# Products for the row maxima of an attention layer: four heads at a time, and a new order of phases on every engine

## The chip, the core and the metric

The kernel runs on one core of a Trainium2 chip. A core has TensorE (matrix products, PE in the profile), VectorE (DVE), ScalarE (ACT), GpSimd (POOL) and SyncE (SP, here only for DMAs). Products land in PSUM, which has 8 banks of 128 x 512 float32 values. Times are microseconds of device time for one execution of the whole kernel; lower is better.

## The reference

The input is `x` of 16 x 512 x 256 float32 values (16 batches of 512 nodes) and an adjacency matrix of 512 x 512. Four graph layers follow each other, each with a residual and a layer norm, `x = layernorm(x + layer(x))`:

- Layer 0 is graph attention with one head: `softmax(leaky_relu(f_i + g_j) masked by adj)` times the node values.
- Layer 1 is attention with 8 heads of 32 values: `softmax(q k^T / sqrt(32) masked by adj) v`, then a projection.
- Layer 2 is a sum over neighbours, `adj @ (x W_j) + degree * (x W_i + b)`.
- Layer 3 is graph attention with 4 heads, an elu, an output head, an elu, a small feed-forward net and a layer norm of its own.

For each softmax the kernel subtracts a row maximum. In layer 1 the maximum comes from a cheap product of the upper parts of q and k, which is done once for the maxima and then again in full for the scores.

## The kernel before

Batches are worked on in a software pipeline. The work on a batch is cut into six streams: `pre` (layer 0, two batches ahead), `mid` (the end of layer 0, layers 1 and 2, one batch ahead), `second` (q, k and maxima of the second group of heads, one ahead), `back` and `att` (layer 3) and `tail` (the last norms, one batch behind). A stream is a row of phases, and one step of the kernel runs each phase once, each stream on its own batch; so the step is the period of the kernel, and there are 16 batches and three more steps for filling and emptying.

The order in which an engine takes the phases is written out by hand in `TURNS`, one list for each engine: `"b2 t m"` means two phases of `back`, one of `tail`, one of `mid`. Every engine runs its list strictly in order (`both`), and waits on semaphores where a phase needs another engine's result. A phase can be empty on an engine and then costs nothing. The names of phases used below:

- `h0`, `g0`, `fb0`, `ab0`: layer 0's values, its row of g, its rows of f (below, top), the sums with exponentials and cuts. `a0`: its attention product, `norm0` the norm behind it. `x1`, `x2`, `x3`, `ht`: transposes.
- `q`, `v`: products for layer 1. `mx g t p`: products for the row maxima of head group `g` (4 heads), tile of rows `t` (4 tiles), part `p`; `mr`: the maxima turned into rows. `st`: the scores in full, four heads. `pv`: weights times values; `on`: division. `w`: projection.
- `mj`, `mi`, `am`: layer 2. `norm1`, `norm2`: norms behind layers 1 and 2.
- `wh h`, `g3 h`, `fb h`, `ab h`, `a3 h t`, `ht h`: values, masks, sums and attention of head `h` of layer 3 (4 is the output head); `val`, `f`, `e`: the output head's values and the feed-forward net. `stats3`, `norm3`, `stats4`, `norm4`: the last two norms. In the text a34.0 is tile 0 of head 4, st0.1 tile 1 of group 0.

What matters for the change:

- `max_scores` (line 671) issues, for each head of a part, one product of 32 rows x 128 columns (line 676). Each head has a bank of its own. `AT_ONCE` gives the heads in a part; `row_maxima` (line 1179) on VectorE adds the mask and reduces each head's bank (line 1184), and after the last tile copies to `max_cols` (line 1191), which `max_to_rows` needs.
- A bank goes to the next product in the order of TensorE's list, always the one that has rested longest; the banks of `top`, `o` and `sum` are held for longer. `free` makes a product wait until the old content of its bank has been moved.
- `mask_rows` (line 1142) and `summed` (line 1163) on VectorE, `exps` on ScalarE and `cut` (line 516, on GpSimd, a product with the adjacency) make the weights of layers 0 and 3 one after the other. `root` (line 504, GpSimd) gives the reciprocal root that `norm` (line 1121) waits for; `norm` is four operations, one for each tile.
- In the elu of layer 3 (`elu_exp`, `elu`) VectorE and ScalarE take turns: the reciprocal, the exponential, the rest.
- SP walks through TensorE's list too: it loads `x_t` behind h01, `x` behind mi1, and stores `out` behind `norm4`; ScalarE's first elu of a batch waits for the store of the one before.
- In the first batch VectorE also makes constants, `dot` among them, which writes to `picked`, as `mask_rows` does.

Of the kernel before, what the change touches and what calls it, by code (L numbers as in the profile page):

```python
# [17 lines left out]
START_MAX = -3e38  # L18


AT_ONCE = {"mx": 2, "st": 4}
STREAMS = {"p": "pre", "m": "mid", "s": "second", "b": "back", "a": "att", "t": "tail"}
TURNS = {
# [12 lines left out]
}  # L36


# [27 lines left out]
def after(b, event):  # L66

    sem, n, step = event
    return sem, b * n + step
# [20 lines left out]
def gat_mix_program(nc, x, x_t, adj, adj_t, w0, a0, wq_t, bq, wk_t, bk, wv_t, bv, wo_t, bo, w2_t, b2, wh, ah, wout,  # L90
# [13 lines left out]
    with ExitStack() as ctx:  # L104
# [3 lines left out]
        def new_semaphore(name):  # L108
            return ctx.enter_context(nc.semaphore(name))
# [89 lines left out]
        def heads_of(kind, p):  # L199

            w = AT_ONCE[kind]
            return range(w * p, w * p + w)

        parts = {kind: range(HG // w) for kind, w in AT_ONCE.items()}

# [52 lines left out]
        for g in range(G1):  # L258
            s = "second" if g else "mid"
# [41 lines left out]
        def bank(key):  # L301
            return banks[place[key]]
# [4 lines left out]
        def filled(key):  # L307
            return full[place[key], stream_of[key]]

        def emptied(key):  # L310
            return drained[place[key], stream_of[key]]

        def product_of(key, batch=0):

            keys = in_turn[place[key], stream_of[key]]
            return filled(key), len(keys), batch * len(keys) + keys.index(key) + 1
# [31 lines left out]
        def stream_and_slope(idx):  # L348
            return ("a", SLOPE_0) if idx == 0 else ("b", SLOPE_3)

        def f_and_g(idx):

            if idx == 0:
                return [vals_0[:, :, H0 + 1 + i] for i in range(4)]
            if idx <= H3:
                return [vals_b[:, 0, :, F + 1 + i * H3 + idx - 1] for i in range(4)]
            return [vals_b[:, H3 % 2, :, F + 1 + i] for i in range(4)]
# [27 lines left out]
        dots = new_semaphore("dots")  # L385
# [637 lines left out]
        def _(dve):  # L1023
            def settled():
                dve.sem_inc(waits_taken, 1)

            taken, parted = [], []

            def dot(dst, m, a):
                if taken:  # L1030
# [111 lines left out]
            def mask_rows(b, idx):  # L1142
                s, slope = stream_and_slope(idx)
                key, r, f_c = ("g", idx), row[s], f_and_g(idx)[0]
                for t in range(T):
                    if t == 0:
                        dve.wait_ge(*after(b, product_of(key)))
                        settled()
                    elif t >= 2:
                        dve.wait_ge(*after(b, sig.value("masked_g_" + s, (idx, t - 2))))  # L1150
                        settled()
                    sem = emptied(key) if t == T - 1 else sig.raised("masked_g_" + s, (idx, t))
                    dve.tensor_tensor_reduce(picked[:, t % 2, :], bank(key)[:], edge_bias[:, t, :], 1.0,  # L1153
                                             START_MAX, ALU.add, ALU.max, r["g_max"][:, t:t + 1]).then_inc(sem, 1)
                dve.wait_ge(*after(b, moved(key)))
                dve.tensor_tensor(r["z_max"][:], r["g_max"][:], f_c, ALU.add).then_inc(sig.raised("z_max_" + s, idx), 1)
                dve.wait_ge(*after(b, sig.value("z_max_" + s, idx)))
                dve.scalar_tensor_tensor(r["m_max"][:], r["z_max"][:], slope, r["z_max"][:], ALU.mult, ALU.max)\
                   .then_inc(sig.raised("m_max_" + s, idx), 1)
                dve.wait_ge(*after(b, sig.value("m_max_" + s, idx)))  # L1160
                dve.tensor_tensor(top_f[:, idx, :], f_c, r["m_max"][:], ALU.subtract).then_inc(sig.raised("top_f_" + s, idx), 1)
# [268 lines left out]
```

## Time and profile before

| | |
|---|---|
| median of 3 runs | 2781.2 us (2779.53 to 2783.17) |
| the profiled execution | 2779.69 us, span of its profile 2777.9 us |
| TensorE busy | 2465.8 us (89%) |
| VectorE busy | 2018.4 us (73%) |
| ScalarE busy | 1068.8 us (38%) |
| GpSimd busy | 768.0 us (28%) |
| mean granted clock of TensorE | 0.953 of full speed |

Busy time is the union of an engine's instructions; the span is from the first to the last. A wait is an idle stretch of an engine, put down to the instruction that released it.

### The profile page before, as it was taken

The numbers are of one execution on the slowest core, as the hardware profiler recorded it, in microseconds if no ns is written. First come the engines' busy times: TensorE is split into PE (matmuls) and PEld (weight loads), VectorE is DVE, ScalarE is ACT, GpSimd is POOL, SyncE is SP. The second block draws the span as 40 slices with busy tenths as digits, with TensorE's granted clock in tenths as the row PEclk, the third lists the DMA queues.
The fourth block names the chain that finished last, engine by engine and source line by source line (L and its number), as shares of the span: only waits on it lengthen the run. The fifth ranks groups of instructions, "written<-read, shape, count | busy, mean of one in ns | idle before, by whom it ended". The sixth has DMA issues, their size and how long they took to land.

```text
span 2777.9 us, 48989 instructions
## 1 busy us (share of the span) xinstructions
PE 2465.8 (89%) x18308; PEld 1852.9 (67%) x18308; DVE 2018.4 (73%) x5474; ACT 1068.8 (38%) x2017; POOL 768.0 (28%) x640
## 2 busy tenths in 40 slices
PE   5789899898989989899898989989898998989876
PEld 3376767667676766767677676766767677666764
DVE  4776776868778687776868777686877868777563
ACT  1234343343524334353443524334352433434331
POOL 1031413224132231413223132332413223141231
PEclk9789999999999999999999999999999999999988
DMA  6000000000000000000000000000000000000000
GB/s 176 9 8 9 8 17 8 16 2 16 9 8 16 8 9 9 16 9 9 16 1 16 9 8 17 8 9 9 16 9 8 16 1 16 2 16 2 1 9 8
DMA packets 30632, 38.92 MB, mean 14 GB/s; under 512 B 2624, under 2 KB 24000, under 8 KB 30400
## 3 DMA queue, kind: packets, MB, share of 16 engines
q1 hardware_dynamic: 30400, 35.79, 4.2%
q8 instruction: 150, 2.46, 0.4%
q14 instruction: 82, 0.67, 0.1%
HBM read 25.30 MB, written 8.39 MB: 12 GB/s over the span
## 4 chain that ended last, share of the span: by engine, by line
PE 62%; DVE 20%; issue 6%; POOL 6%; ACT 2%; DVEq 0%; POOLq 0%
PE bank L658 19%; PE bank L854 8%; PE bank L602 8%; PE bank L745 4%; PE bank L751 4%; PE bank L726 3%; PE bank L596 3%; POOL exp_b L519 3%; PE bank L676 3%; DVE picked L1153 2%; DVE h_sb L1124 2%; PE bank L628 2%; PE bank L789 2%; DVE exp_b L1171 2%; DVE xb L1124 2%
## 5 line engine op out<-in xcount | busy, mean ns | idle before, releaser
L519 POOL TENSOR_TENSOR exp_b<-exp_b,edge_t 128x512 int32<-128x512 int32 x320 | 404.7, 1290 | 1137.1 <-ACT exp_b L911 1137.1
L658 PE MATMUL bank<-vals_b,exp_b 128*128 128x257 f32 x2560 | 618.5, 390 | 17.6 <-POOL exp_b L519 17.5
L658 PEld LDWEIGHTS bank<-vals_b,exp_b 128*128 128x128 f32 x2560 | 474.0, 192 | 126.5 <-issue 35.7
L1184 DVE CUSTOM_DVE_ANT_0 bank<-bank,edge_bias 128x512 f32<-128x512 f32 x512 | 340.8, 719 | 63.5 <-PE bank L676 63.5
L1001 ACT ACTIVATE h_sb<-bank,rden_g_b 128x256 f32<-128x256 f32 x320 | 151.6, 474 | 527.9 <-DVE rden_g_b L1347 525.9
L945 ACT ACTIVATE exp_a<-bank 128x512 f32<-128x512 f32 x512 | 264.3, 603 | 179.5 <-PE bank L734 179.5
L911 ACT ACTIVATE exp_b<-exp_b,vals_b 128x512 f32<-128x512 f32 x320 | 218.2, 727 | 131.3 <-DVE exp_b L1171 131.3
L1153 DVE CUSTOM_DVE_ANT_0 picked<-bank,edge_bias 128x512 bf16<-128x512 f32 x384 | 242.0, 686 | 15.2 <-PE bank L628 11.1
L854 PE MATMUL bank<-wo_sb,ht_all 128*128 128x260 f32 x1024 | 230.7, 384 | 10.1 <-ACT ht_all L892 10.1
L1171 DVE SCALAR_TENSOR_TENSOR exp_b<-below_b,vals_b,bank 128x512 f32<-128x512 f32 x320 | 221.5, 742 | 16.8 <-PE bank L628 16.8
L1339 DVE TENSOR_SCALAR h_sb<-h_sb 128x256 f32<-128x256 f32 x320 | 99.7, 312 | 173.1 <-ACT h_sb L1001 173.1
L854 PEld LDWEIGHTS bank<-wo_sb,ht_all 128*128 128x128 f32 x1024 | 192.5, 190 | 40.2 <-issue 12.6
L602 PE MATMUL bank<-wh_hi,xu_hi 128*128 128x256 f32 (+1 forms) x512 | 163.7, 320 | 4.3 <-DVE xu_lo L1104 2.0
L892 ACT ACTIVATE vals_b<-bank 128x512 f32<-128x512 f32 (+2 forms) x224 | 104.0, 483 | 156.3 <-PE bank L602 112.7
L1342 DVE SCALAR_TENSOR_TENSOR h_sb<-bank,rden_g_b,h_sb 128x256 f32<-128x256 f32 x320 | 154.9, 484 | 11.3
L1235 DVE RECIPROCAL o_t<-bank 128x512 f32<-128x512 f32 x32 | 107.3, 3352 | 72.1 <-PE bank L751 72.1
L602 PE MATMUL bank<-wh_lo,xu_hi 128*128 128x256 f32 (+1 forms) x512 | 154.1, 301 | 0.0
L602 PE MATMUL bank<-wh_hi,xu_lo 128*128 128x256 f32 (+1 forms) x512 | 153.3, 299 | 0.0
L892 ACT ACTIVATE ht_all<-bank 128x512 f32<-128x512 f32 x160 | 92.2, 597 | 119.4 <-PE bank L596 118.8
L745 PE MATMUL bank<-exp_a,vals_a 128*32 128x512 f32 x1024 | 137.9, 609 | 0.0
L726 PE MATMUL bank<-qk 32*128 32x512 f32 x1536 | 132.2, 428 | 4.2 <-ACT exp_a L945 1.7
L751 PE MATMUL bank<-exp_a,vals 128*32 128x512 f32 x1024 | 134.7, 596 | 0.0
(174 smaller groups left out, 4557.6 us busy)
## 6 DMA issues: line engine op xcount, KB each, us to landing
x_t<-in_x_t SPq DMA_DIRECT2D x16, 512.0 KB, 3.7
xa<-in_x SPq DMA_DIRECT2D x16, 512.0 KB, 3.9
out<-h_sb SPq DMA_DIRECT2D x16, 512.0 KB, 2.9
edge_tiles<-xb SPq DMA_DIRECT2D x16, 128.0 KB, 5.7
exp_b<-in_adj SPq DMA_DIRECT2D x1, 1024.0 KB, 7.9
edge_t<-in_adj_t SPq DMA_DIRECT2D x1, 1024.0 KB, 10.1
wo_sb<-in_L_gnn_W_out SPq DMA_DIRECT2D x1, 1024.0 KB, 8.0
ht_all<-in_L_gnn_W_heads SPq DMA_DIRECT2D x8, 128.0 KB, 4.9
```

Source lines behind the costliest of these rows:

```text
L519: pool.tensor_tensor(high_exp(idx, j).bitcast(I32), high_exp(idx, j).bitcast(I32), edge_t[:, j, :], ALU.mult)\
L602: last = pe.matmul(dst, lhs[a](k), rhs[z](k), start=k == 0 and i == 0, stop=k == ks - 1 and i == 2)
L658: last = pe.matmul(bank(key)[:, i * width:(i + 1) * width], high_exp(idx, c)[:, t * P:(t + 1) * P], vals[:, c, 0:width], start=c == 0, sto ...
L726: pe.matmul(bank(("st", g, t, hh))[:], qk_of[g][k_part][at, t * P:(t + 1) * P], qk_of[g][q_part][at, :], start=i == 0, stop=False)
L745: last = pe.matmul(bank(("o", g))[at, :], vals_a[:, t, h * D1:(h + 1) * D1], exp1(g, t, hh), start=t == 0, stop=t == T - 1)
L751: last = pe.matmul(bank(("sum", g))[at, :], vals_0[:, 0, 0:1].to_broadcast([P, D1]), exp1(g, t, hh), start=t == 0, stop=t == T - 1)
L854: last = pe.matmul(bank(key)[:, 0:F + 4], ht_all[:, c, t * P:(t + 1) * P], wo3_sb[:, c, :], start=c == 0, stop=c == H3 * KF - 1)
L911: act.activation(high_exp(idx, j), high_exp(idx, j), ACT.Exp, bias=f_and_g(idx)[2][:, j:j + 1])\
L945: act.activation(exp1(g, t, hh), bank(key)[:], ACT.Exp, scale=SCALE1).then_inc(emptied(key), 1)
L1153: dve.tensor_tensor_reduce(picked[:, t % 2, :], bank(key)[:], edge_bias[:, t, :], 1.0, START_MAX, ALU.add, ALU.max, r["g_max"][:, t:t + 1] ...
L1171: dve.scalar_tensor_tensor(high_exp(idx, j), below_row(idx), f_and_g(idx)[3][:, j:j + 1], bank(("top", idx))[:], ALU.max, ALU.add)\
L1184: dve.tensor_tensor_reduce(bank(key)[:], bank(key)[:], edge_bias[:, t, :], 1.0, START_MAX, ALU.add, ALU.max, max_c[:, g, t, hh:hh + 1]).th ...
```

## The change

`AT_ONCE["mx"]` goes from 2 to 4. So a group's tile has one phase `mx` instead of two, with four products, each in a bank of its own; a step has 141 phases in each list instead of 149. All four lists of `TURNS` are new. On VectorE `dots_done` is added: ahead of the first reduction of `mask_rows` it waits until the dot products issued so far have ended, if there are new ones.

```
--- before.py
+++ after.py
@@ -18,21 +18,21 @@
 START_MAX = -3e38
 
 
-AT_ONCE = {"mx": 2, "st": 4}
+AT_ONCE = {"mx": 4, "st": 4}
 STREAMS = {"p": "pre", "m": "mid", "s": "second", "b": "back", "a": "att", "t": "tail"}
 TURNS = {
-    "tensor": ("b2 t m t m b4 m p m b2 t b5 m b2 m a b m2 b a m a b a m b2 s a m b m3 b a2 m a m a m s a t s m s p "
-           "a s m s m b s m2 b m b3 s2 m b a b2 s m a2 m a m b m a m b m b m a m2 a2 b m a2 b m a m a b m2 a p "
-           "a3 m a b p m b m2 p b2 m a4 m a b p a b m a m a p m p a2"),
-    "vector": ("b2 t m t m b m b5 m t p b3 m b t b3 m2 b3 a m a m a2 m b2 a s m3 a m2 b m a m a2 s a s m s m s m s "
-           "b2 s m b m3 b3 a s b a s m2 a m a b2 m s a m b a b p b m a b3 m a m3 a4 m a3 m a m2 a p m a b6 p m "
-           "p m p m a2 m a2 m a m2 a2 p a p m a2"),
-    "scalar": ("b3 t b t b3 m p b m b m3 b4 t m b2 a b m2 b m a2 b a2 m s m2 b2 m3 s b2 a2 s m a2 m a s m2 a p m b "
-           "m4 b s m s b s2 b2 a b2 s2 b a2 m a m b m a b m b2 m t m2 b m2 b m a2 m a3 p a m2 a2 m a4 b4 m b2 "
-           "p m4 a p a m a2 p m a4 p2 m a2"),
-    "gpsimd": ("b2 t a b t m b2 m2 b3 t b4 m b3 m a b m3 b m b m a m4 a m s b t p b a s m b m b m a b m s a2 s m "
-           "a2 m s m a p m3 a b s2 m b s a b2 a m a2 m s2 b m3 b a m2 b a2 p a b a b a2 m2 b2 m a b2 a2 m a m "
-           "a m b a2 b2 a2 b m2 a b m2 b a m p a p2 m2 a m p a p a"),
+    "tensor": ("t2 p b t b m2 b2 m2 b2 m b m b3 m b m2 b3 m2 s b p a4 m b2 m b3 a b s b a m b a s a3 m2 b m3 b4 s "
+           "m a s a b2 s m a m b a3 b m3 b m2 b m2 a2 b a2 b a m a p m a2 m3 a3 m a p b m2 b m t m2 a3 p a m b "
+           "m2 b2 a3 p a p2 a b a"),
+    "vector": ("t3 p b2 t b2 m3 b m b m b m b m b4 m2 b m b m2 b s a2 m a2 b3 a2 b2 s b m2 b2 a2 b s m a2 b3 m4 a "
+           "b s2 a m b2 m3 a b m a m a m a2 b m p b2 a b m b m a4 p m a m2 a m a2 m a2 b2 m b2 p m b m b m p m "
+           "a2 s a2 p m2 a p2 a2 m a3"),
+    "scalar": ("b2 t b t m b m b m p b m2 b2 m b m b t b5 s m s a m3 a p b m a2 m b a b5 a m b a2 b s a2 m4 b a m "
+           "b2 s b m2 b s a s b a p m a b a b a m b m3 b2 m3 b a m a m a m a t a4 m2 a2 m a2 b m2 b2 p m b3 p "
+           "a4 m2 a2 p2 m p a m a2 m a"),
+    "gpsimd": ("t s b t a3 m t a2 b a s a b3 a2 b s t a3 m2 b m3 b2 m b a b p b m2 b m a2 b a m b s b2 m5 b4 s b2 "
+           "m a p m a b m2 a b m b2 a m b2 m2 b s a2 m b2 m a b m a m b p a m a b a2 b m5 b2 a m2 b m b a2 b m "
+           "a2 p b m a m2 a p a m p3 m a2"),
 }
 
 
@@ -1024,7 +1024,12 @@
             def settled():
                 dve.sem_inc(waits_taken, 1)
 
-            taken, parted = [], []
+            taken, parted, waited = [], [], [0]
+
+            def dots_done():
+                if len(taken) > waited[0]:
+                    dve.wait_ge(dots, len(taken))
+                    waited[0] = len(taken)
 
             def dot(dst, m, a):
                 if taken:
@@ -1144,6 +1149,7 @@
                 key, r, f_c = ("g", idx), row[s], f_and_g(idx)[0]
                 for t in range(T):
                     if t == 0:
+                        dots_done()
                         dve.wait_ge(*after(b, product_of(key)))
                         settled()
                     elif t >= 2:
```

The new lists, written out around the places that matter:

- TensorE begins a step with `h00 x3.0 x3.1 a0.0 a0.1 wh0.0 to wh0.3 x1 g30 q0 fb0 v mx0.0 mx0.1 wh1.0 wh1.1 mx0.2 mx0.3 q1 g31 h01 a30.0 to a30.3 mr0 fb1 st0.0 ht0.0 wh2.0 mx1.0 wh2.1 ht0.1 st0.1 g32 a31.0`, and ends it with `val0 val1 val2 x2 val3 fb0(layer 0) g34 mj0 mj1 fb4 mi0 mi1 am0 a34.0 to a34.3 am1 ht4.0 ht4.1 f0 f1 e0 e1`. Before, it began with `x3.0 x3.1 a0.0 a0.1 wh0.0 to wh0.3 h00 g30 fb0 wh1.0 x1 wh1.1 g31 q0 a30.0 fb1 v`, with the maxima of group 0 spread among a30.1 to a30.3, q1 and wh2, and ended with `a34.3 am0 ht4.0 ht4.1 am1 f0 f1 e0 e1`.
- VectorE begins with `stats3 norm3 stats4 x3 norm4 a0 stats0 norm0`, the rounding of f and g behind wh0.3, `x1 g30 q0 ab0 mx0.0 to mx0.3 g31 q1 a30 ab1 mx1.0`. Before: `x3 stats3 a0.0 norm3 a0.1 stats0`, the rounding, `g30 norm0 stats4 ab0 x1 norm4 g31 q0 ab1.0 ab1.1`, then elu tiles of a30 and maxima in turns.
- GpSimd has, around the second root, `fb2-row, cut ab0.0 of layer 0, root 2, cuts 1 to 3`; before, `fb2-row, cuts 0 and 1, root 2, cuts 2 and 3`. The beta row is added behind root 4; before, ahead of root 0.
- ScalarE has `a30.0 a30.1 h01 mr0 a30.2 a30.3 st0.0 ab1.0 ht0.0 ab1.1 to ab1.3 wh2.0`.
- SP has `h01`, then `norm4`, then `mi1`; before, `norm4` came first.

## Rows read from the trace of the kernel before

**Rows 1.** The page, busy time of each engine, share of span and instructions.
```profile
PE 2465.8 (89%) x18308; PEld 1852.9 (67%) x18308; DVE 2018.4 (73%) x5474; ACT 1068.8 (38%) x2017; POOL 768.0 (28%) x640
```

**Rows 2.** The page, chain of work that ended last, by engine.
```profile
PE 62%; DVE 20%; issue 6%; POOL 6%; ACT 2%; DVEq 0%; POOLq 0%
```

**Rows 3.** Timeline of SP's queue: start us, us, stores of `out` (line 470).
```profile
349.03 0.39 SPq L470 DMA_DIRECT2D out<-h_sb  x1
...
2331.29 0.38 SPq L470 DMA_DIRECT2D out<-h_sb  x1
...
2497.58 277.38 SPq L470 DMA_DIRECT2D out<-h_sb  x3
```

**Rows 4.** Busy us in eleven steps, 514.2 to 2331.3: sum, then mean.
```profile
sum 1817.10, PE 1664.74 PEld 1256.51 DVE 1362.23 ACT 731.76 POOL 525.94; mean PE 151.34 PEld 114.23 DVE 123.84 ACT 66.52 POOL 47.81
```

**Rows 5.** Waits of TensorE, 345 to 2331: total us, times, longest us.
```profile
PE bank L628 <- DVE top_f L1161: 61.5, 25, 3.5
PE bank L628 <- DVE g_r L1129: 54.9, 24, 3.3
PE bank L873 <- ACT ht_all L892: 10.4, 12, 0.9
PE bank L658 <- POOL exp_b L519: 9.0, 24, 0.5
...
PE bank L854 <- ACT ht_all L892: 7.3, 12, 0.6
```

**Rows 6.** Chain of work at the seam, in time: start us, us, what.
```profile
1304.29 2.52 POOL h_sb L514 x2
1306.81 2.46 POOL exp_a L519 x2
1309.27 0.99 POOL rstd_a L507
```

**Rows 7.** Timeline of VectorE at the seam: start us, us, instruction, waits.
```profile
1310.36 3.29 DVE L1124 TENSOR_SCALAR xb<-o_t,mv_a,rstd_a 128x256 f32<-128x256 f32 x4 [0.98 <-POOL rstd_a L507]
...
1320.11 1.66 DVE L1374 SCALAR_TENSOR_TENSOR h_sb<-h_sb,mv_b,gamma_bc 128x256 f32<-128x256 f32 x4
1321.68 1.67 DVE L1380 SCALAR_TENSOR_TENSOR h_sb<-h_sb,rstd_b,xbb 128x256 f32<-128x256 f32 x4
...
1329.97 1.38 DVE L1124 TENSOR_SCALAR xa<-xa,mv_a,rstd_a 128x256 f32<-128x256 f32 x4
...
1337.00 4.59 DVE L1124 TENSOR_SCALAR h_sb<-h_sb,mv_b,rstd_b 128x256 f32<-128x256 f32 x4
...
1368.48 0.18 DVE L1191 CAST max_cols<-max_c 128x16 fp32r<-128x16 f32 x1 [0.23 <-DVE max_c L1184]
```

**Rows 8.** Timeline of TensorE around products for the maxima (L676).
```profile
1215.15 0.50 PE L676 MATMUL bank<-qk 32*128 32x512 f32 x2
1215.58 1.06 PE L745 MATMUL bank<-exp_a,vals_a 128*32 128x512 f32 x8
...
1226.42 0.51 PE L676 MATMUL bank<-qk 32*128 32x512 f32 x4
1226.85 1.07 PE L745 MATMUL bank<-exp_a,vals_a 128*32 128x512 f32 x8
...
1360.32 0.58 PE L676 MATMUL bank<-qk 32*128 32x512 f32 x3
...
1362.37 0.39 PE L602 MATMUL bank<-wh_hi,xu_hi 128*128 128x256 f32 x1 [0.16 <-DVE max_c L1184]
```

**Rows 9.** The page, the reduction to maxima: busy us, mean ns, idle before.
```profile
L1184 DVE CUSTOM_DVE_ANT_0 bank<-bank,edge_bias 128x512 f32<-128x512 f32 x512 | 340.8, 719 | 63.5 <-PE bank L676 63.5
```

**Rows 10.** Line 1124, normalising a tile for `h_sb`: duration ns min/median/max.
```profile
L1124 DVE TENSOR_SCALAR h_sb<-h_sb,mv_b,rstd_b x64: 407/1361/1385, 344.3 to 2774.1; 128x256 f32<-128x256 f32 x64
```

**Rows 11.** Timeline of TensorE: am1, and `top` ahead of `v`.
```profile
1303.90 2.12 PE L810 MATMUL bank<-qk,adj_t_r 128*128 128x256 f32 x16
...
1344.77 0.38 PE L628 MATMUL bank<-ident_b,top_f 128*128 128x128 bf16 x4 [3.46 <-DVE top_f L1161]
```

## The prediction, made before the changed kernel was run

> **What bounds the kernel now.** I read the busy line of the page first: TensorE is busy 89% of the span, VectorE 73% [rows 1]. The chain of work that ended last agrees: 62% TensorE, 20% VectorE [rows 2]. The stores on SP's queue give the rhythm: from 349.03 to 2331.29 us lie 12 steps of 165.2 us each; ahead of them 349 us of filling, behind them 447 us with the last whole step and the emptying [rows 3]. Over eleven such steps TensorE is busy 151.3 us of each, VectorE 123.8 [rows 4], so TensorE stands for 13.9 us per step.
>
> The waits of TensorE over the 12 steps say where: per step 5.1 us for `top_f`, 4.6 us for `g_r` of VectorE, 0.9 and 0.6 us for ScalarE's drains of `ht_all`, 0.75 us for GpSimd's cuts [rows 5]. Nearly all of it lies in one seam of the step: the end of one batch's last layer and the start of the next one's. There the chain runs GpSimd (fb2, two cuts, the root), then VectorE almost without a break [rows 6]. Call T the end of the transposes `ht` of the output head, 1303.90 (am1 starts there in the old order [rows 11]). `norm2` starts at 1310.36, T+6.5, and VectorE reaches `max_cols` of group 0 at 1368.48 [rows 7], T+64.8 at its end. Outside this seam TensorE is nearly never short of work. So two things count: work taken off TensorE, and when VectorE gets through the seam.
>
> **TensorE's part of the change.** A step has 16 pairs of products for the maxima and will have 8 fours. The price of a four can be read: where the old order sets two pairs back to back (`mx` 1.3.0 and 1.3.1), the four matmuls start at 1226.42 and the next work at 1226.85, 0.43 us; a lone pair takes the same, 1215.15 to 1215.58 [rows 8]. So heads 2 and 3 are free beside heads 0 and 1. By busy time line 676 takes 125.7 us, 7.9 us per step; eight fours of 0.50 us are 4.0. I take 3.9 us per step off TensorE, 147.4 us left. Upper bound 4.4 us (fours at 0.43 us). Lower bound 1.7: the old order has the pairs in 12 places, the new one has 8 fours, four places of 0.43 us less; the rest is a place of three pairs that took 2.05 us, 1360.32 to 1362.37 [rows 8], as it was held up by VectorE's drains, and such a hold could come back. VectorE does the same 512 reductions of 0.72 us, one each 0.65 us [rows 7, 9]: nothing is saved there, and nothing on ScalarE or GpSimd.
>
> The Trainium skill, TensorEngine Tiling (Array Packing), § PSUM Bottleneck, says that tiling speeds up TensorE and not the emptying of PSUM, which may become the bottleneck; it speaks against this change. By it the 16 heads of group 0 would cost their 10.4 us of drains wherever nothing else is ready. The next part shows how far that holds here.
>
> **The order of phases, up to `max_cols`.** I worked through the new orders from T with the durations of the rows and the bank that each phase inherits (the banks go round in order of use, so each phase waits for what was drained about eight fills ago). VectorE's list in the seam is nearly the same set of work as before (the norms 2, 3, 4 and 0, the sums, two rounds of row masks, 16 maxima, four elu tiles, eight sums of rows), 58.3 us in the old trace. Differences:
> - Start: GpSimd does one cut ahead of root 2 and not two: 1.25 us earlier, T+5.2 [rows 6].
> - `norm2`: the three other cuts now run beside it, not two. It took 3.2 us (four tiles); a blocked tile costs about 1.3 us, a free one 0.33 (`norm0`, four tiles in 1.30 [rows 7]). Three blocked: 4.3 us, 1.1 more.
> - `norm4`: it took 4.5 us beside a run of cuts [rows 7]. It now runs beside the two additions of beta: two blocked tiles, 3.2 us, 1.3 less. If all are blocked 5.4, if none 1.3.
> - `norm0` follows `stats0` at once and waits for root 0: 1.1 us more (the root takes 0.99 [rows 6]). Before, the masks hid it.
> - Small gaps after `stats0` and in the rounding, 0.7 us, and waits for banks and products among the maxima, 1.9 us, go away, since 16 maxima now run in two blocks of eight; one blocked elu tile, 0.35 us.
> - ScalarE's list has the drain of `mr0` ahead of elu 2 and 3 of the first head, and TensorE issues `mr0` after the fourth `a30`. VectorE comes to elu 2 at T+56 and finds mr0 drained, and so ScalarE free, at T+57.5; with the elu's own 0.5 us behind it I take 1.7 us more.
> Sum: +1.1 -1.3 +1.1 -0.7 -1.9 -0.35 +1.7 = -0.35. VectorE is through at T+5.2+57.9 = T+63.1, 1.6 us earlier than before.
>
> The price of the blocked tiles comes from the rows: line 1124 took 407 ns at its least and 1361 ns at the median for `h_sb`, where GpSimd runs beside it [rows 10]. The Trainium skill, SBUF — State Buffer, § the shared port pair, calls the pair an exclusive lock held for the whole instruction. The trace agrees (1361 ns is about one GpSimd operation more), and by the rule as by the rows norm4 beside two additions has two blocked tiles.
>
> **TensorE in the same stretch.** It will stand more, not less, at first. VectorE ends norm2 at T+9.5, e0 and e1 at 12.3, then come `stats3` 0.5, `norm3` 3.2 [rows 7], `stats4` 1.8 and only then x3's low parts, 1.2: T+19.0. TensorE has f (1.2 wait and 3.6), e (0.9 and 3.7), h00, x3 and a0 (5.4) and is there at T+14.8: `wh0` waits 4.2 us and ends at T+22.1. VectorE goes on with norm4 3.2, a0 3.6, stats0 0.55 and root 0's 1.1: the first tile of norm0 is there near T+27.7, so `x1` waits 5.6 us. The first eight maxima fill all eight banks, and `wh1` and the second eight follow VectorE's drains. In exchange the 3.5 us wait for `top_f` ahead of `v` [rows 11] goes, since q0 or h01 and four `a30` now lie between masks and `top`. `f0` comes right behind `ht` and waits 1.2 us for ScalarE, as am1 has moved ahead of T. When VectorE is through, TensorE has in hand, against before: a31.0, a31.1 (3.7 us) not yet done; h01, mr0, st0.0 and the first four of group 1 done (3.4); am1 (2.0) done ahead of T; the maxima 1.9 cheaper. Before it had passed 64.8 - 10.9 idle = 53.9 us of its 151.3; now 53.9 - 3.7 - 2.0 + 3.4 - 1.9 = 49.7 of 147.4. It then comes to st0.1, whose second bank held wh2.0. ScalarE drains that one behind elu 3 (T+59.4), four exponentials of st0.0 (2.4 us), four of ab1 (2.9), ht0.0 (0.6) and itself (0.6): T+65.9.
>
> From there TensorE sets the pace in both. Left: 147.4 - 49.7 = 97.7 us. Idle behind it: 3.0 us before; now fb0 (1.2 us) lies between the last `val` and `g34`, and am0 ahead of a34.0, which leaves about 1.1. Step: 65.9 + 97.7 + 1.1 = 164.7 us against 64.8 + 97.4 + 3.0 = 165.2. So nearly the whole 3.9 us is given back in the seam, and 0.5 us per step stays.
>
> **What else moves.** SP: the store of `out` now stands behind the load of x_t, so behind h01, about T+48, and no longer right behind `norm4`. ScalarE's first elu of the next batch waits for it; the store lands 3 us after issue, T+51, and VectorE comes to that elu at T+53: no cost, with 1 to 2 us to spare. The x load waits for mi1 as before. `dots_done` adds a wait in the first batch alone, on the engine's own finished work: under 1 us. The last step runs without the middle of the next batch, bound by latency: `g32` and its masks now run under a31, which I estimate at 4.5 us saved, and `fb1` behind four a30 at 1.5 us lost.
>
> **Sum.** The profiled execution took 2779.7 us (span 2777.9); 14 steps x 0.5 = 7 us, and 3 us in the last: 2770 us. The median of the runs, 2781.2, is 1.5 above the profiled one, which I leave inside the range.
>
> **Rivals.**
> - Slower: VectorE comes through the seam later. Norm2 and norm4 blocked on all tiles (5.4 us each, +1.1 and +2.2) make a step of 168.0, 2.8 more than before: x14 = 39, so 2818. It decides from 0.6 us per step on. The same sign has the eight banks: if the maxima of group 1 (1.2 and 1.3, with 5.2 us of drains over 4.1 us of other work) hold TensorE 1 to 2 us more per step, 2790. For it: the seam has VectorE without a gap. Against: 1.6 us in hand.
> - The saving stays: if the stand on TensorE is as long as before, 3.9 x 16 = 62 us, 2718. For it: TensorE is the bound for 100 us of each step. Against: the waits for `norm0` and x3 above.
> - No change: the 0.5 us is lost on one more wait: 2780. A measurement of this kernel tells about 0.2% (5.6 us) from nothing.
> - That fours cost as two pairs is excluded by the row of four.
>
> **Numbers.** Forecast 2770 (its own range 2750 to 2774) 0.37; the saving stays 0.13; no change 0.14; slower 0.36. So faster by over 0.2% 0.50, within 0.14, slower 0.36. The range reaches to 2715 and 2815.
>
> **What would show it.** Line 676 at about 4 us per step and TensorE's busy time at 147 to 148; a wait before x1 of 4 us or more, one for xu_lo before wh0; no long wait for `top_f`; `max_cols` of group 0 about 63 us behind T; norm4 between 1.3 and 5.4 us. I am wrong if the stand of TensorE per step is under 14 us, or over 19.

## The result, and the profile after

The changed kernel took 2754.1 us (median of 4 runs, 2752.33 to 2755.2), the kernel before 2780.36 on the same chip: ratio 0.9903, 95% interval 0.9886 to 0.992. Forecast were 2770 us and the range 2715 to 2815. The profiled execution has a span of 2750.5 us, 27.4 less than before, and a mean granted clock of 0.956 (0.953 before). Busy times of the page and the reduction to maxima, against [rows 1, 9]:

```profile
PE 2431.5 (88%) x18308; PEld 1852.3 (67%) x18308; DVE 1981.7 (72%) x5474; ACT 1079.0 (39%) x2017; POOL 762.8 (28%) x640
...
L1190 DVE CUSTOM_DVE_ANT_0 bank<-bank,edge_bias 128x512 f32<-128x512 f32 x512 | 335.7, 728 | 50.6 <-PE bank L676 50.4
```

TensorE has 34 us less work and the span is 27 us shorter: its share hardly moves. VectorE makes the same 512 reductions at the same price (728 ns).

The rhythm stands in SP's queue. The store now goes out right behind another DMA, so the loads of `xa` (line 465 here) are the cleaner marks. Start and duration in us:

```profile
154.59 0.37 SPq L465 DMA_DIRECT2D xa<-in_x  x1
...
298.75 0.37 SPq L465 DMA_DIRECT2D xa<-in_x  x1
...
1342.85 0.37 SPq L458 DMA_DIRECT2D x_t<-in_x_t  x1
1343.26 0.47 SPq L470 DMA_DIRECT2D out<-h_sb  x1
...
2428.27 0.37 SPq L465 DMA_DIRECT2D xa<-in_x  x1
2460.56 287.03 SPq L470 DMA_DIRECT2D out<-h_sb  x3
```

From 298.75 to 2428.27 are 13 steps of 163.81 us. Before, the same marks stood at 153.44, 307.47 and 2456.09: 165.28 per step. So the 27.4 us come apart like this: 13 steps x 1.47 = 19.1; the stretch between the first two marks 144.16 against 154.03 = 9.9; ahead of it +1.15, behind the last mark 322.2 against 321.8, +0.4. Ten steps of the changed kernel, busy us summed and then their mean, against [rows 4]:

```profile
sum 1638.60, PE 1495.28 PEld 1146.26 DVE 1218.39 ACT 672.26 POOL 474.53; mean PE 149.53 PEld 114.63 DVE 121.84 ACT 67.23 POOL 47.45
```

TensorE works 149.5 us per step (151.3 before) and stands 14.3 (13.9). Line 676 alone takes 5.4 us per step, 7.75 before, both over ten steps: of these 2.3 us, 1.8 show in TensorE's busy time. Its stand hardly grew, but it moved. The waits of TensorE between 345 and 2310 us (total us, times, longest), against [rows 5]:

```profile
PE bank L602 <- DVE xu_lo L1109: 52.0, 12, 4.3
PE bank L596 <- DVE xa L1129: 38.1, 12, 3.4
PE bank L726 <- DVE h_sb L1348: 13.3, 12, 1.4
PE bank L873 <- ACT ht_all L892: 10.5, 12, 0.9
...
PE bank L676 <- DVE max_c L1190: 6.5, 22, 0.4
PE bank L628 <- DVE g_r L1134: 4.8, 12, 0.4
```

The waits for `top_f` and `g_r` are gone (9.7 us per step before, 0.4 now). In their place stand `wh0` for x3's low parts (4.3), `x1` for norm0 (3.2) and st0.0 for the bank of the first elu tile (1.1). All lie in the seam. One seam in VectorE's timeline, against [rows 7]; T, the end of `ht`, is 1292.46 here:

```profile
1297.67 4.15 DVE L1129 TENSOR_SCALAR xb<-o_t,mv_a,rstd_a 128x256 f32<-128x256 f32 x4 [2.21 <-POOL rstd_a L507]
...
1310.02 1.28 DVE L1109 TENSOR_TENSOR xu_lo<-bank,xu_hi 128x512 fp32r<-128x512 f32 x2
1311.24 3.29 DVE L1129 TENSOR_SCALAR h_sb<-h_sb,mv_b,rstd_b 128x256 f32<-128x256 f32 x4
...
1319.81 1.38 DVE L1129 TENSOR_SCALAR xa<-xa,mv_a,rstd_a 128x256 f32<-128x256 f32 x4 [1.13 <-POOL rstd_a L507]
...
1342.49 0.18 DVE L1197 CAST max_cols<-max_c 128x16 fp32r<-128x16 f32 x1 [0.19 <-issue]
...
1349.00 0.29 DVE L1345 TENSOR_SCALAR h_sb<-h_sb 128x256 f32<-128x256 f32 x1 [1.80 <-ACT h_sb L1001]
```

norm2 starts at T+5.2 (forecast T+5.2) and takes 4.1 us (4.3); x3's low parts end at T+18.8 (T+19.0); norm4 takes 3.2 us (3.2), both from their start to the next operation's; norm0 starts at T+27.35 (its first tile was forecast ready near T+27.7). The last line was not forecast: VectorE stands 1.8 us at the first elu (0.54 before), because ScalarE stands there for the store. GpSimd beside it:

```profile
1292.85 2.50 POOL L514 TENSOR_TENSOR h_sb<-h_sb,fb_bc 128x512 f32<-128x512 f32 x2 [8.91 <-PE bank L596]
1295.31 1.27 POOL L519 TENSOR_TENSOR exp_a<-exp_a,edge_t 128x512 int32<-128x512 int32 x1
1296.53 1.02 POOL L507 TENSOR_TENSOR rstd_a<-var_eps_a,neg_half 128x4 f32<-128x4 f32 x1
1297.52 3.82 POOL L519 TENSOR_TENSOR exp_a<-exp_a,edge_t 128x512 int32<-128x512 int32 x3
...
1311.17 2.56 POOL L514 TENSOR_TENSOR xbb<-xb,beta_bc 128x512 f32<-128x512 f32 x2
```

The three cuts from 1297.52 lie under norm2, the two beta additions from 1311.17 under norm4: three tiles and two tiles that take a GpSimd operation more each. The root that norm2 waits for stands behind the `fb2` row and one cut. And TensorE, against [rows 8]:

```profile
1311.45 0.36 PE L602 MATMUL bank<-wh_hi,xu_hi 128*128 128x272 f32 x1 [4.33 <-DVE xu_lo L1109]
...
1320.37 2.21 PE L596 MATMUL bank<-ident_r,xa 128*128 128x128 f32 x8 [3.10 <-DVE xa L1129]
...
1330.85 1.37 PE L676 MATMUL bank<-qk 32*128 32x512 f32 x7
1332.63 0.49 PE L676 MATMUL bank<-qk 32*128 32x512 f32 x1 [0.41 <-DVE max_c L1190]
...
1336.31 0.71 PE L676 MATMUL bank<-qk 32*128 32x512 f32 x4
1337.17 0.83 PE L676 MATMUL bank<-qk 32*128 32x512 f32 x4 [0.15 <-DVE max_c L1190]
```

A four of group 0 takes 0.7 to 0.8 us here and not 0.5: its heads wait inside the four for banks that VectorE is still draining.

### The profile page after: what moved, and what is told of

Read it like the earlier page. It is cut to its first block and busy times, and to the rows that moved or that the text cites. A ratio compares the mean times of both kernels' runs of the same rounds, so it can differ in the third digit from the quotient of the medians.

```text
span 2750.5 us, 48975 instructions
## 1 busy us (share of the span) xinstructions
PE 2431.5 (88%) x18308; PEld 1852.3 (67%) x18308; DVE 1981.7 (72%) x5474; ACT 1079.0 (39%) x2017; POOL 762.8 (28%) x640
## 5 line engine op out<-in xcount | busy, mean ns | idle before, releaser
L658 PE MATMUL bank<-vals_b,exp_b 128*128 128x257 f32 x2560 | 586.6, 384 | 6.2 <-POOL exp_b L519 6.0
L1159 DVE CUSTOM_DVE_ANT_0 picked<-bank,edge_bias 128x512 bf16<-128x512 f32 x384 | 241.9, 687 | 29.3 <-PE bank L628 25.4
L602 PEld LDWEIGHTS bank<-wh_hi,xu_hi 128*128 128x128 f32 x512 | 106.2, 207 | 98.0 <-issue 74.6
L507 POOL TENSOR_TENSOR rstd_a<-var_eps_a,neg_half 128x4 f32<-128x4 f32 x48 | 48.9, 1018 | 418.1 <-DVE var_eps_a L1124 418.1
L602 PE MATMUL bank<-wh_lo,xu_hi 128*128 128x256 f32 (+1 forms) x512 | 155.9, 305 | 0.0
L726 PE MATMUL bank<-qk 32*128 32x512 f32 x1536 | 126.2, 429 | 24.9 <-DVE h_sb L1348 13.9
L745 PE MATMUL bank<-exp_a,vals_a 128*32 128x512 f32 x1024 | 146.4, 611 | 1.8 <-DVE max_c L1190 1.8
```

Source lines behind the costliest of these rows:

```text
L602: last = pe.matmul(dst, lhs[a](k), rhs[z](k), start=k == 0 and i == 0, stop=k == ks - 1 and i == 2)
L658: last = pe.matmul(bank(key)[:, i * width:(i + 1) * width], high_exp(idx, c)[:, t * P:(t + 1) * P], vals[:, c, 0:width], start=c == 0, sto ...
L745: last = pe.matmul(bank(("o", g))[at, :], vals_a[:, t, h * D1:(h + 1) * D1], exp1(g, t, hh), start=t == 0, stop=t == T - 1)
```

## The experiments

My theory after the result: the seam is paced by VectorE's one list, so a microsecond taken from that list there, or from what holds it up, is a microsecond per step; TensorE's own stand in the seam costs nothing. The rivals: TensorE's waits are what costs (then x3 first is the cure), or the gain is that of the fours alone and the order is worth nothing. Ratios are to the kernel before. The diffs of the orders are in names of phases.

To see where an edit acts, VectorE's step is cut in two at marks of its timeline: the first stretch from the start of norm2 to the end of ab1's sums (the seam), the second from there to the next norm2. In the changed kernel they take 59.2 and 104.6 us, means of twelve steps, as all such figures below.

### The fours alone, in the order of before

Before's lists, each two pairs made one phase, at the place of the second pair (`dots_done` stays in, in this run and the next):

```
-AT_ONCE = {"mx": 2, "st": 4}
+AT_ONCE = {"mx": 4, "st": 4}
 tensor:  fb1 v
-mx0.0.0 ab1.0 a30.1 mx0.0.1 a30.2
+        ab1.0 a30.1 mx0.0   a30.2
...
```

> The order of before, with one edit alone: the two pairs of products of each tile stand together as a four (at the place of the second pair, on every engine), so 8 fours and no new order otherwise. Theory: the seam is paced by VectorE's list, so the maxima of group 0, which lie in the seam, give nothing back; the four fours of group 1 lie where TensorE sets the pace and save 4 x 0.43 = 1.7 us per step. 14 steps: 24 us, so about 2756 us. Rival 1, the saving of the fours is whole wherever they stand: 3.9 us x 16 = 62 us, 2718 us. Rival 2, the four asks for four free banks at once and waits for VectorE's drains: no gain or a loss, 2780 us or more. If it lands near 2754, the fours alone explain the result and the new order nothing.

Measured: 2824.93 us, ratio 1.0163 (1.0149 to 1.0177), step 168.3. The theory's forecast fell, the rival that fours hurt held. One of VectorE's waits, in the kernel before and in this one, then TensorE's of this one:

```profile
DVE rden_g_b L1347 <- PE bank L658: 57.6, 72, 1.8
```

```profile
DVE rden_g_b L1345 <- PE bank L650: 105.2, 71, 3.9
```

```profile
PE bank L676 <- DVE max_cols L1189: 16.4, 12, 1.4
```

VectorE stood 57.6 us at this place in the kernel before and 105.2 now, 4.0 us more per step: it has four reductions in a row, then stands for tiles of layer 3's attention (`a3`) that TensorE had not made yet. But only part of the loss lies in the seam. From norm4 to `max_cols` of group 0 VectorE takes 33.9 us (33.2 before), from there to `max_cols` of group 1 28.4 (26.0), and from there to the next norm2 79.4 in both. So I tried the place of the first pair too, expecting to lose less but still to lose.

> The order of before with fours again, but each at the place of the first pair on every engine, where the first try had the place of the second and came out at 2825 us. It tells whether fours hurt the old order at any place. Theory: a four asks VectorE for 2.6 us of drains in one piece and TensorE for four banks, among phases that were laid out for 1.3 us pieces, so elu tiles and sums are delayed behind it: slower than before again, 2790 to 2825 us. Rival, the place alone was bad: below 2780 us, 2756 us if the fours of group 1 save 1.7 us per step.

Measured: 2796.97 us, 1.0074 (1.006 to 1.0089), step 165.8. Its new wait is TensorE's at st0.2, for a bank that VectorE is still reducing, 1.7 us per step:

```profile
PE bank L718 <- DVE max_c L1182: 20.7, 12, 1.7
```

Here the seam even got shorter, 30.8 us from norm4 to `max_cols` of group 0, and all of the loss lies behind it, 28.8 us to `max_cols` of group 1. In both places the fours alone lose. The gain of the change comes with its order.

### Pairs in the new order

`AT_ONCE` back to 2; in group 1 TensorE issues the second pair one phase later, in group 0 both at one place:

```
-AT_ONCE = {"mx": 4, "st": 4}
+AT_ONCE = {"mx": 2, "st": 4}
 tensor:
-mx1.0   a31.0 ...
+mx1.0.0 a31.0 mx1.0.1 ...
```

> The changed kernel with the fours of group 1 split again: AT_ONCE 2, all lists as after the change with two pairs in each four's place, but on TensorE the second pair of each tile of group 1 stands one phase later. This measures the price of a pair against a four where TensorE sets the pace: four more places of 0.43 us, 1.7 us per step, x 14 = 24 us, 2778 us. Rival, the order alone makes the result and fours cost nothing less: 2754 us. If the first pairs fill holes of VectorE's, it could come out in between.

Measured: 2790.45 us, 1.004 (1.0028 to 1.0053), step 166.0. Pairs cost 2.2 us per step more in the new order. Group 0 keeps nearly the order of the fours here, so this is the worth of the fours in group 1: somewhat more than the 1.7 us that was expected. The marks agree: the seam takes 58.9 us, and the second stretch, where VectorE reduces group 1, 107.2. So the fours of group 1 save 2.2 us per step in the new order, while in the old one the stretch between the two `max_cols`, where group 1 lies too, got 2.3 and 2.7 us longer with them. That the time is lost there because VectorE's work comes in lumps fits the waits above, but is not tried by itself.

### The store ahead of the load of x_t

```
+        merged["sync"] = [at for at in merged["tensor"] if at != ("tail", "norm4")]
+        merged["sync"].insert(merged["sync"].index(("pre", ("h0", 1))), ("tail", "norm4"))
...
-            both("tensor", {"pre": pre_stream, ...
+            both("sync", {"pre": pre_stream, ...
```

> The changed kernel, with one edit: SP issues the store of the output ahead of the load of x_t and not behind it. In the trace after the change ScalarE's first elu waits for the store, and VectorE stands 1.80 us at this elu instead of 0.54. Theory, this store sits on the chain that paces the seam: 1.26 us less on VectorE, of which the drain of mr0 on ScalarE takes 0.6 back, so 0.6 to 1.2 us per step, 2738 to 2746 us. Rival, TensorE has other work to fill the stand: no change, 2754 us.

Measured: 2740.51 us, 0.9857 (0.9842 to 0.9872), step 163.0. The theory held: 13.6 us below the changed kernel. The seam is 0.9 us shorter, not 1.26: with the store's stand gone, the third elu tile stands 0.65 us longer, for ScalarE's drain of mr0, as expected. The store and who waited for it, first in the changed kernel, then in this one, where nobody does:

```profile
L470 SPq DMA_DIRECT2D out<-h_sb x16: 372/468/1028, 359.9 to 2747.2; - x16
...
  ACT h_sb L1001: 59.3, 12
...
DMA to landing us min/median/max: 2.9/5.2/5.6
```

```profile
L464 SPq DMA_DIRECT2D out<-h_sb x16: 372/384/387, 332.0 to 2738.0; - x16
...
DMA to landing us min/median/max: 2.9/2.9/3.0
```

Issued 0.4 us behind the 512 KB load the store lands after 5.2 us, alone after 2.9. The Trainium skill, DMA: Bandwidth & Descriptors, § Two DMAs through the same engine are not ordered, says that within one queue of one DMA engine the descriptors start in order. These two runs agree: behind the load the store lands 2.3 us later. That all of the 2.3 us is the wait for its turn is not shown.

### x3 ahead of stats3 on VectorE

```
 vector:
-stats3 norm3 stats4 h00 x3.0 x3.1 norm4
+x3.0 x3.1 stats3 norm3 stats4 h00 norm4
```

> The changed kernel, with one edit: VectorE makes the low parts of x3 ahead of stats3, norm3 and stats4. The wait of TensorE for xu_lo, 4.3 us per step, should fall to about 1 us and wh0 end some 5 us earlier. Theory, VectorE's list as a whole paces the seam, and it is as long as before: TensorE only waits later, for norm0, so 2754 us within 6. Rival, TensorE's own stand is what costs (4.3 us and the low clock behind it): 4 us or more per step, so 2700 us or less.

Measured: 2760.98 us, 0.993 (0.9917 to 0.9942), step 164.5. TensorE's largest wait went away and nothing was gained; the step is even 0.65 us longer. It stood elsewhere instead, 10.4 us per step at these two places together, against 7.5 for the two largest waits of the changed kernel:

```profile
PE bank L594 <- ACT vals L884: 82.0, 11, 7.6
PE bank L588 <- DVE xa L1121: 32.5, 11, 3.0
```

The last fill of wh0 inherits the bank of h00, and ScalarE's drain of it waits for VectorE's first operation of `a0`. So the edit did not take TensorE's stand away; VectorE's list filled it up again at another place. The 0.65 us are in that list too. In the changed kernel x3's low parts cover the root that norm4 waits for, and now nothing does:

```profile
1319.12 3.26 DVE L1121 TENSOR_SCALAR h_sb<-h_sb,mv_b,rstd_b 128x256 f32<-128x256 f32 x4 [1.12 <-POOL rstd_b L499]
```

The seam takes 59.9 us (59.2), the second stretch 104.6 in both: TensorE stands 2.9 us more per step at the two places, and the step grows by what the seam of VectorE grew.

### The beta row later on GpSimd

```
 gpsimd:
-... a31.0 wh0.0 wh0.1 wh0.2 a31.1 a31.2 wh0.3 ... stats0 g30 norm0 x1 q0 fb0
+... a31.0 a31.1 a31.2 ... stats0 norm0 x1 q0 wh0.0 wh0.1 wh0.2 wh0.3 g30 fb0
```

On GpSimd only the first of these phases does anything: it adds beta.

> The changed kernel, with one edit: GpSimd adds the beta row behind the row of bo and ahead of the first cuts, and no longer beside norm4. The four tiles of norm4 should take 1.3 us and not 3.2. Theory, VectorE's list paces the seam, so 1.9 us shorter means up to 1.9 us per step: x 14 = 27 us, 2728 us. Rival, something else (ScalarE's drains, GpSimd) is as late: no change, 2754 us.

Measured: 2726.27 us, 0.9807 (0.9793 to 0.982), step 161.9: 28 us below the changed kernel, from two additions that now start 25.4 us behind norm2's start and not 13.5. The tiles of norm4 (duration ns min/median/max, first and last start), in this kernel:

```profile
L1121 DVE TENSOR_SCALAR xb<-o_t,mv_a,rstd_a x64: 400/1277/1359, 163.3 to 2581.9; 128x256 f32<-128x256 f32 x64
L1121 DVE TENSOR_SCALAR h_sb<-h_sb,mv_b,rstd_b x64: 403/407/1367, 331.1 to 2721.3; 128x256 f32<-128x256 f32 x64
```

norm4 (second line) now takes 1.38 us for its four tiles, 3.29 in the changed kernel. norm2 (first line) still has its cuts beside it. The seam is 57.3 us, 1.9 shorter, and the second stretch again 104.6.

That norm4 alone gives the same 1.9 us is in part luck. The moved additions now lie beside an operation of the row masks on 128x4 values, which takes 1.14 us and not 0.16:

```profile
1315.75 1.14 DVE L1156 SCALAR_TENSOR_TENSOR m_max_b<-z_max_b 128x4 f32<-128x4 f32 x1
```

Against it, VectorE's stands for q0, 0.9 us per step in the changed kernel, are gone here; more on them below.

The store and the beta row together:

> The changed kernel with the two edits that each gained alone: the beta row added later on GpSimd (2726 us alone) and the store ahead of the x_t load on SP (2740 us alone). Both shorten the one list of VectorE in the seam, one after the other, so they should add: -28 and -13 us, 2713 us. Rival, the stretch is by then paced by something else: no better than 2726 us.

Measured: 2716.77 us, 0.9774 (0.976 to 0.9787), step 161.14. Per step the two alone gave 0.80 and 1.93 us, together 2.67: they add up, as two pieces of one list do.

### The rows of f of layer 0 behind g34 on TensorE

```
 tensor:
-x2 val3 fb0(layer 0) g34 mj0
+x2 val3 g34 fb0(layer 0) mj0
```

> The changed kernel, one edit: on TensorE the rows of f of layer 0 (fb0) go behind g34 again, as before the change, so that nothing covers VectorE's rounding behind the last val. Theory, this is outside VectorE's stretch, so TensorE's new stand counts in full: 1.2 us less cover, about 0.9 to 1.2 us per step, x 14 = 13 to 17 us, 2769 us. Rival, g34 later is made up by VectorE or the cuts of the output head: 2754 us.

Measured: 2756.57 us, 0.9918 (0.9904 to 0.9932), step 163.9: no change, as the rival had it, but not for its reason. TensorE waits more for `g_r` (4.8 us in all before this edit):

```profile
PE bank L620 <- DVE g_r L1126: 15.5, 12, 1.3
```

The wait does cost: TensorE stands 0.9 us more per step there, and the second stretch takes 105.5 us, not 104.6. So the theory was right about this place. The seam took it back, 58.5 us and not 59.2. VectorE's waits for ScalarE's parts of q and k, in the changed kernel and in this one:

```profile
DVE qk L1111 <- ACT qk L897: 10.2, 22, 0.6
```

```profile
DVE qk L1103 <- ACT qk L889: 3.5, 12, 0.6
```

These are the stands for q0. ScalarE waits there for the products of q0, whose mean granted clock is 0.75 in the changed kernel and 0.97 here. So two effects of about one size cancel, by luck.

### norm4 under root 0, with and without ScalarE's part

On top of store and beta, norm4 goes behind `stats0`, so that it fills VectorE's 1.1 us wait for root 0. In the first of two kernels ScalarE also drains `mr0` two phases later:

```
 vector:
-x3.0 x3.1 norm4 ... a0.1 stats0 norm0
+x3.0 x3.1       ... a0.1 stats0 norm4 norm0
 scalar (first kernel alone):
-mr0 a30.2 a30.3
+a30.2 a30.3 mr0
```

> The two edits of e7, and two more. VectorE makes norm4 behind stats0, so that it fills the 1.1 us in which norm0 waits for root 0; and ScalarE drains mr0 behind the fourth elu of the first head. VectorE's list is shorter by 1.1 us, plus 0 to 0.5 us of the elu: x 14 = 15 to 22 us below e7, about 2695 us. Rival, TensorE's list (147 us and its fixed waits) or ScalarE is the bound by then: within 5 us of e7.

Measured: 2736.3 us, 0.9845 (0.9832 to 0.9859), step 162.4: 20 us worse than without these edits. The seam got shorter as meant, 54.7 us after 56.5, but the second stretch went from 104.6 to 107.6. Of this kernel, TensorE's waits and one of them in the timeline:

```profile
PE bank L720 <- ACT max_rows L886: 26.3, 12, 2.5
...
1344.05 1.65 PE L720 MATMUL bank<-qk 32*128 32x512 f32 x12 [2.12 <-ACT max_rows L886]
```

st0.0 waits 2.1 us for the drain that I had put off, and in 1344.0 to 1347.4, right behind that stand, the granted clock is 0.53, next to the lower of its two levels. My forecast had taken the drain for something that delays elu tiles; it feeds TensorE. And here a stand of TensorE does cost: the second stretch is 3.0 us longer, with the stand of 2.1 us and the low clock behind it. So the edit alone:

> e7 (beta row later, store first) and VectorE's norm4 behind stats0, without the move of mr0's drain on ScalarE that came with it in e8. In the trace of e8 the first tile of norm0 came 1.1 us earlier as meant, but TensorE then waited 2.1 us at st0.0 for max_rows, which ScalarE drained only behind the fourth elu. Theory, that drain alone made e8 lose: here 1.1 us per step below e7, 2700 us within 5. Rival, norm4 in its new place costs something itself: 2717 us or more.

Measured: 2703.35 us, 0.9727 (0.9714 to 0.9739), step 160.3, 0.8 us per step gained.

### Root 2 first on GpSimd, and all of it

```
 gpsimd:
-f0 ab0.0(layer 0) (am1) f1 stats2
+(am1) stats2 f0 ab0.0(layer 0) f1
```

On top of store and beta, root 2 goes ahead of the `fb2` row and the first cut.

> e7 with one more edit: GpSimd makes root 2 ahead of the fb2 row and of the first cut. norm2 can start about 2.7 us earlier (T+2.5 instead of T+5.2), but four GpSimd operations run beside it and block all four tiles (5.2 us instead of 4.1), and e0 waits for TensorE until about T+7.5: net 1 to 1.5 us less at the head of VectorE's list, so 2717 - 14 to 20 = about 2700 us. Rival, the blocked tiles take back all of it: 2717 us.

Measured: 2701.31 us, 0.9717 (0.9705 to 0.973), step 160.0.

> The edits of e10 and e11 together. If both shorten the same list of VectorE: the sum, 2717 - 15 - 17 = about 2685 us. If TensorE or ScalarE paces the stretch by then, it stays at the better of the two.

Measured: 2685.07 us (2683.86 to 2686.29), 0.9661 (0.9648 to 0.9673), step 158.8. This version, with store, beta, norm4 and root 2, beats both kernels. Its busy times, and its largest wait of TensorE:

```profile
PE 2405.6 (90%) x18308; PEld 1824.5 (68%) x18308; DVE 1981.2 (74%) x5474; ACT 1078.0 (40%) x2017; POOL 766.7 (29%) x640
...
PE bank L596 <- DVE xu_lo L1103: 33.4, 11, 3.0
```

It does the same work in the same instructions; TensorE's busy time is 26 us lower than in the changed kernel. The mean granted clock is 0.967 against 0.956; that the two belong together is my reading, not tried by itself.

Its gain over the kernel with store and beta alone, 2.33 us per step, is more than the 0.81 and 1.17 of its two edits. Alone, norm4 behind `stats0` left VectorE standing 0.4 us per step for ScalarE's drain of wh0 ahead of the rounding; with root 2 earlier that drain comes in time. All kernels in the new order, us per step on VectorE, from norm2 to norm2 (the steps between loads, given above, cover other stretches and differ by up to 0.1):

| kernel | first stretch (seam) | second stretch | step |
|---|---|---|---|
| changed kernel | 59.2 | 104.6 | 163.9 |
| store first | 58.3 | 104.6 | 163.0 |
| beta row later | 57.3 | 104.6 | 161.9 |
| both | 56.5 | 104.6 | 161.1 |
| both, norm4 behind stats0 | 55.7 | 104.6 | 160.3 |
| both, root 2 first | 57.7 | 102.3 | 160.0 |
| all four | 56.5 | 102.3 | 158.8 |
| x3 first | 59.9 | 104.6 | 164.5 |
| fb0 behind g34 | 58.5 | 105.5 | 164.0 |
| pairs | 58.9 | 107.2 | 166.1 |
| both, norm4, mr0's drain later | 54.7 | 107.6 | 162.4 |

An edit of VectorE's list in the seam moves the first column and leaves the second; what holds up TensorE behind the seam moves the second. Root 2 ahead of the row and the cut brings norm2 forward, which ends the second stretch 2.4 us earlier, and costs 1.2 in the first, where all four tiles of norm2 now lie beside GpSimd's work.

## Why the prediction came out as it did

The sign, the place and the engine that paces it were right; the gain was forecast at 10 us and is 26, because several terms had the wrong size and one stretch was not looked at. Step by step:

- **VectorE's way through the seam** is what the forecast rested on, and its marks held within 0.4 us up to norm0. That this list paces is shown by the table above: four edits took 0.80 (store), 1.93 (beta row), 0.81 (norm4) and 1.17 us (root 2) off the step, and the first three took all of it off the seam, while x3 first gave TensorE another place to stand and lengthened the step by what VectorE's seam grew.
- **"No cost" of the store, "with 1 to 2 us to spare"**: failed. The landing was taken from a store that stood alone (3 us) and is 5.2 behind the load. ScalarE waited 59.3 us over 12 steps, and VectorE's stand ahead of the first elu grew by 1.26 us.
- **ScalarE's drain of mr0 ahead of elu 2, 1.7 us**: not there. ScalarE drained mr0 in the gap between two elu tiles, and VectorE's stand at elu 2 is 0.54 us, as at every tile. Against this 1.7 stand the 1.26 of the store and 1.5 us of stands that the forecast did not have: 0.32 and 0.16 us for ScalarE's parts of x1, 0.20 and 0.61 for those of q0, 0.19 ahead of `max_cols`. The longest:

```profile
1328.52 0.75 DVE L1111 SCALAR_TENSOR_TENSOR qk<-bank,bk_c,qk 128x512 fp32r<-128x512 f32 x1 [0.61 <-ACT qk L897]
```

  The sums of head 1 end at T+64.2 (T+63.1 forecast), and st0.1 starts at T+66.3 (T+65.9). That they come so near is luck: 1.7 us that were not there stand against 2.8 that were.
- **Products for the maxima, 3.9 us per step**: mis-sized. Measured 2.3, inside the bounds 1.7 to 4.4 that the rows of before gave. The low bound's reason was right: the fours of group 0 are held by VectorE's drains. Its count was one short: the old order has the pairs in 13 places, not 12, so by its own rule it is 2.15. The price of a four without such a hold, 0.5 us, is seen in group 1.
- **The wait before x1, 5.6 us**: 3.1. norm0 was on time, but TensorE came later to it. The first head's values took 5.9 us against 3.2 before, for two reasons seen in the rows: 0.77 us of waiting for ScalarE's drain of h00, and a mean granted clock of 0.71 in that stretch, part of it at each of the two levels, after a stand of 4.3 us, where before it was 1.00. In `x1` behind the next stand the clock is 0.50, which is 1.2 GHz, and in the first half of q0 0.65. The first row is of the kernel before:

```profile
1318.70:1321.90 3.20, 3.20 (x28) 3.20 (x27) 3.13 (x10) 1.19 (x3) 0.85 (x1) 1.00 0.00 0
```

```profile
1311.40:1317.30 5.90, 5.04 (x24) 4.56 (x24) 5.79 (x13) 1.48 (x4) 2.33 (x2) 0.71 0.00 0
1320.40:1324.00 3.60, 3.60 (x24) 3.18 (x24) 3.02 (x12) 1.20 (x2) 1.28 (x2) 0.50 0.00 0
1324.00:1326.20 2.20, 2.20 (x9) 1.77 (x8) 2.20 (x7) 0.60 (x1) 1.21 (x1) 0.65 0.00 0
```

(columns: stretch, its us, busy us of TensorE, weight load, VectorE, ScalarE and GpSimd, granted clock, DMA share, GB/s). The slow wh0 cost nothing that the rows show, but the slow q0 did: q0 starts 4.3 us behind norm0 both in the changed kernel and in the one with fb0 behind `g34`, and VectorE stands 0.9 us per step for it in the first, where its clock is 0.75, and 0.3 in the second, at 0.97. So the clock behind a stand of TensorE can reach the list that paces.
- **Work and idle time behind st0.1**: 97.7 and 1.1 us forecast, 96.7 and 0.8 measured. Here lie 1.3 us in the gain's favour, of which the seam takes back 0.4: the step is 163.8 and not 164.7. The term that was given for the shorter idle time, layer 0's fb0 as cover ahead of `g34`, held: without it the second stretch is 0.9 us longer.
- **The last step, 3 us saved**: +0.4, so the step failed. **The first full step, 9.9 us saved**: not forecast at all, and a third of the gain. It belongs to the new order, as the kernels with the old order and fours had 157.5 and 155.9 there and all those with the new one 144 to 147. Part of it is work that changed its place: TensorE is busy 141.2 us between these two marks before and 133.6 now, with 18 instructions fewer, and has 17 more behind the last mark, where the time hardly moved. Which edit of the order does it was not tried and stays open. In sum, the profiled spans differ by 27.4 us and not by 10: 12.1 more over the steps, 9.9 from the first full step, and 4.6 less at the two ends.
- **The signs that the forecast named.** Those for xu_lo, `top_f` and norm4 came. Line 676 takes 5.4 us per step and not about 4, TensorE is busy 149.5 and not 147 to 148, and the wait before x1 is 3.1 and not 4 or more. `max_cols` of group 0 ends at T+50.2 and not at about T+63: in the new order the four elu tiles and ab1's sums stand behind it, so the T+63.1 of the sum was the end of ab1's sums, and the sign was put at the wrong place. TensorE's stand of 14.3 us is just inside the 14 to 19.
- **Rivals.** The slower one needed VectorE late by 0.6 us per step and more; the seam was 0.4 late and the rest paid for it. Its 2818 us lay outside the stated range, which ended at 2815. The runs with the fours alone show a second way to be slower, by 17 and 45 us. The rule that the forecast weighed (the Trainium skill, TensorEngine Tiling (Array Packing), § PSUM Bottleneck) says that tiling speeds up TensorE and not the emptying of PSUM. The runs agree where VectorE still drains the banks, in group 0 (0.7 to 0.8 us for a four) and in the old order (1.7 us per step at st0.2); in group 1 of the new order a four takes 0.5 us.

## What to carry to other kernels

When four in-order engines share a step, find the engine whose list has hardly a gap in the stretch where the bound engine stands, and change that list: here edits of 1 to 2 us there gave 13 to 28 us in all, while the edit against the largest wait of the busiest engine only moved that wait. Cut the step in two at fixed marks and look at both parts: two runs here came out right or unchanged with effects that cancelled. When products are issued in larger blocks, look at what their consumer does between blocks; the gain has to be bought with an order that keeps the consumer fed with other work. Ahead of each norm that VectorE does in SBUF, look at what GpSimd does at that moment, and ahead of each DMA that someone waits for, at what was issued just before it.

## What the runs showed of the hardware

- A 128x256 normalising tile on VectorE takes 407 ns alone and 1277 to 1361 ns beside GpSimd's operations of 1.27 us, one of them per tile in alternation. The Trainium skill, SBUF — State Buffer, § Who interferes with whom, says that the engine that issues first gets the shared ports for its whole instruction and the other is blocked. The runs agree, and they give the price: moving two such additions away from norm4 was worth 28 us. A VectorE operation on 128x4 values that then lay beside them took 1.14 us instead of 0.16.
- A store that lands in 2.9 us takes 5.2 when it goes out behind a 512 KB load on the same queue.
- The mean granted clock was 0.71, 0.50 and 0.53 in stretches behind stands of TensorE of 4.3, 3.1 and 2.1 us; behind the first, the first head's values took 5.9 us, 0.8 of them a wait, instead of 3.2.
